# Moving each scale's chain of small steps, and the first work of the next stage, around the turns of a two-pass kernel

**Profiler page.** How to read it: one execution, slowest core, us unless ns; L and a number is a source line. 1 busy time by engine, 2 the same in 40 slices (tenths; PEclk the granted TensorE clock), 3 DMA queues, 4 the chain that set the end, 5 groups by cost and what they waited for, 6 DMA issues and landing times.

```text
span 3083.0 us, 63330 instructions
## 1 busy us (share of the span) xinstructions
PE 2921.4 (95%) x20790; PEld 2025.7 (66%) x20790; DVE 2716.7 (88%) x5906; ACT 2181.7 (71%) x4510; POOL 1879.6 (61%) x4658
## 2 busy tenths in 40 slices
PE   3999999999999999999999999999999999999984
PEld 2677777557777765677776667777755777776552
DVE  3788888889999989899998989999989999998975
ACT  1677767887777779677676977776788777777941
POOL 1577766437777753777776357777744777775342
PEclk9999999999999999999999999999999999999987
DMA  1011111002222210222221012222100222221024
GB/s 50 17 40 33 33 33 33 9 17 64 64 64 65 72 39 1 67 72 69 64 64 48 1 48 64 64 64 64 56 25 17 64 64 67 72 68 33 5 83 133
DMA packets 30939, 154.80 MB, mean 50 GB/s; under 512 B 6483, under 2 KB 6676, under 8 KB 30612
## 3 DMA queue, kind: packets, MB, share of 16 engines
q1 hardware_dynamic: 30612, 150.74, 17.5%
HBM read 76.06 MB, written 74.66 MB: 49 GB/s over the span
## 4 chain that ended last, share of the span: by engine, by line
POOL 44%; PE 32%; issue 17%; DVE 3%; ACT 2%; DMA 0%; POOLq 0%; SPq 0%; DVEq 0%
PE ps L1016 9%; PE ps L1065 8%; PE ps L941 5%; POOL eq L434 5%; POOL mo_x L387 5%; POOL mo_t L387 4%; POOL nxy L416 3%; POOL ninv L421 3%; POOL mo_x L380 3%; POOL ny L414 3%; POOL nxy L418 2%; POOL cinv L428 2%; PE ps L905 2%; POOL mo_t L372 1%; POOL n2c L402 1%
## 5 line engine op out<-in xcount | busy, mean ns | idle before, releaser
L941 PE MATMUL ps<-wfT,xn 97*112 97x384 f32 x1792 | 729.9, 515 | 3.4 <-DVE cosb L691 2.8
L1016 PE MATMUL ps<-tok,w1T 98*128 98x392 f16 x2880 | 615.1, 337 | 1.6 <-ACT turns L564 1.6
L505 ACT ACTIVATE sq<-ps 112x384 f32<-112x384 f32 x896 | 432.4, 490 | 212.9 <-PE ps L941 209.8
L757 DVE TENSOR_REDUCE hmax<-ps 128x1 f32<-128x392 f32 x720 | 393.7, 561 | 61.0 <-PE ps L1016 49.1
L1016 PEld LDWEIGHTS ps<-tok,w1T 98*128 98x128 f16 x2880 | 284.6, 99 | 203.9 <-issue 48.6
L941 PEld LDWEIGHTS ps<-wfT,xn 97*112 97x112 f32 x1792 | 275.9, 181 | 191.6 <-issue 54.4
L681 DVE TENSOR_REDUCE n<-sq 112x32 f32<-112x1536 f32 (+1 forms) x256 | 394.3, 1540 | 7.1 <-ACT sq L505 3.9
L561 ACT ACTIVATE turns<-ps,scale 128x1176 f32<-128x1176 f32 x240 | 367.9, 1533 | 43.0 <-DVE scale L777 38.7
L448 POOL CAST turns<-turns 128x392 f16<-128x392 f32 x240 | 169.3, 706 | 353.5 <-ACT turns L561 352.0
L472 ACT ACTIVATE xnT<-ps,mo_x 112x96 f32<-112x96 f32 x896 | 304.1, 447 | 68.8 <-POOL mo_x L389 68.8
L832 DVE SCALAR_TENSOR_TENSOR turns<-turns 128x1176 f16<-128x1176 f32 x240 | 333.5, 1390 | 0.0
(11 more groups left out here) (136 smaller groups left out, 6339.5 us busy)
## 6 DMA issues: line engine op xcount, KB each, us to landing
xbuf<-in_x SPq DMA_DIRECT2D x64, 588.0 KB, 4.7
out<-xbuf SPq DMA_DIRECT2D x64, 588.0 KB, 6.0
turns<-out SPq DMA_DIRECT2D x60, 588.0 KB, 6.3
out<-turns SPq DMA_DIRECT2D x60, 588.0 KB, 4.4
cst<-in_constants SPq DMA_DIRECT2D x1, 644.0 KB
tok<-in_L_ffn_W SPq DMA_DIRECT2D x2, 142.5 KB
wf<-in_L_conv_Wf SPq DMA_DIRECT2D x1, 144.0 KB
tok<-in_L_conv_Wv SPq DMA_DIRECT2D x1, 144.0 KB
```

The lines of the kernel that those rows point to most:

```text
L505: nc.scalar.activation(sq[:, t, :], bank(2 + t % 2, TN, D), ACT.Square).then_inc(f_sq, 1)
L757: v.tensor_reduce(o, bank(6 + u % 2, 128, HT), AX.X, ALU.max, apply_absolute_value=True)\
L941: mm(bank(2 + t % 2, TN, D), xn[:, k % 2, t * TN:(t + 1) * TN], wfT[:, :], start=True, stop=True)\
L1016: ins = mm(dst, w1T[:, c * 128:(c + 1) * 128], tok[:, bass.ds(place, 1), part, s * HT:(s + 1) * HT].rearrange("p a n -> p (a n)"), start=p ...
```

**Old kernel.**

- time, median of 3 runs: 3082.18 us (3080.43 to 3089.51)
- the profiled execution: time, span: 3084.92 us, 3083.0 us
- busy TensorE matmul (PE): 2921.4 us (95%)
- busy VectorE (DVE): 2716.7 us (88%)
- busy ScalarE (ACT): 2181.7 us (71%)
- busy GpSimd (POOL): 1879.6 us (61%)
- mean granted clock of TensorE: 0.974

**Computes.**

```python
x = x + conv_ref(_ln_c(x), Wf, bf, Wv, bv, Wp, bp, alpha, beta)   # clustering attention
t = to_tokens(x)
t = t + ffn_ref(_ln_t(t), W1, b1, W2, b2)

def quantize_groupwise(x):               # 5 groups of 6 images; the last 2 images stay zero
    gamma = max(abs(x[group]))
    xq[group] = clip(x[group] * 128 / (gamma + 1e-5), -128 + 1e-5, 128 - 1e-5)

def ffn_ref(x):
    h = quantize_groupwise(x @ sign(W1 - mean(W1)).T + b1)
    h = gelu(h)                          # exact
    return quantize_groupwise(h @ sign(W2 - mean(W2)).T + b2)
```

**Modification.** The up tiles swap their banks: even ones use 3 to 5, odd ones 0 to 2. With this the first up tile waits for the attention's use of banks 2 to 5 alone, and the wait for bank 0 stands behind it. VectorE takes the column maxima of the hidden values right after the group's last hidden tile, inside the pipeline. At the turn to the next attention TensorE waits only until Gelu has read all up tiles. The second scale's chain is taken from the pass's end and stands in the first step of the next group in which t is transposed (TensorE) and its statistics are taken (VectorE). Behind the last group, whose images take no part in the network, the chain keeps its place.

```diff
--- before.py
+++ after.py
@@ -557,7 +557,7 @@
 
                     reached(act, bh_ps, i + 1)
                     reached(act, b_lo, i - 2)
-                    h = 3 * (k % 2)
+                    h = 3 - 3 * (k % 2)
                     nc.scalar.activation(gel[:, k % 3, :].rearrange("p (c n) -> p c n", c=FC), ps[:, h:h + 3, 0:HT],
                                          ACT.Gelu, scale=scale[:, 0:1]).then_inc(b_gelu, 1)
                     reached(act, by_ps, i - 2)
@@ -629,8 +629,14 @@
             assert count[0] == DVE_ALL
 
 
-            def stats(s, b0):
-                def step(k, q, place, use):
+            def second_scale(g):
+                largest_of_row(2 * g, 1)
+                group_scale(2 * g, 1)
+
+            def stats(s, b0, g=0):
+                def step(k, q, place, use):
+                    if s == "t" and place == 0 and g > 0:
+                        second_scale(g)
                     done(dve, s + "_T", q)
                     done(dve, s + "_rstd", q - 2)
                     for t in range(T):
@@ -756,6 +762,9 @@
                         o = hmax[:, bass.ds(place * (2 * FC) + u, 1)]
                         v.tensor_reduce(o, bank(6 + u % 2, 128, HT), AX.X, ALU.max, apply_absolute_value=True)\
                             .then_inc(h_max, 1)
+                    if u1 == 2 * FC and place == GQ - 1:
+                        reached(dve, h_max, (q + 1) * (2 * FC))
+                        largest(hmax[:, :], 0, 128)
                 return step
 
             def largest(src, i, rows):
@@ -808,14 +817,12 @@
                          (R, 1, h_largest(2, 3), FFN), (A, 1, second_heads), (R, 1, h_largest(3, 5), FFN),
                          (X, 1, pooled), (M, 1, cosine), (X, 1, centers), (A, 1, residual(0)),
                          (R, 1, h_largest(5, 6), FFN), (A, 1, residual(1)), (X, 1, center_floor),
-                         (A, 0, maxima), (X, 1, q_scaled), (R, 0, stats("t", 6), FFN),
+                         (A, 0, maxima), (X, 1, q_scaled), (R, 0, stats("t", 6, g), FFN),
                          (R, 0, scaled(g, part), FINAL), (X, 1, q_placed), (M, 0, norms(0, TA)),
                          (X, 0, stats("x", 0)), (A, 0, masked), (R, 0, finish(part), FINAL)]
 
             def group(g, part):
                 pipeline(dve, g, part, attention(g, part))
-                reached(dve, h_max, g * (GQ * 2 * FC) + GQ * 2 * FC)
-                largest(hmax[:, :], 0, 128)
                 largest_of_row(2 * g + 1, 0)
                 group_scale(2 * g + 1, 0)
                 def first_chunk(k, i, place):
@@ -840,12 +847,11 @@
                 second_pass(dve, g, [(0, first_chunk), (4, y_largest), (1, low_parts)])
                 reached(dve, b_ymax, g * (2 * GQ) + 2 * GQ)
                 largest(ymax[:, :], 1, C)
-                largest_of_row(2 * g + 2, 1)
-                group_scale(2 * g + 2, 1)
 
             group(0, "first")
             for g in range(1, GROUPS):
                 group(g, "middle")
+            second_scale(GROUPS)
             pipeline(dve, GROUPS, "last", attention(GROUPS, "last"))
 
         @block.tensor
@@ -884,7 +890,8 @@
                     else:
                         done(pe, "t_done", q + 1 - k % 2)
                         reached(pe, h_max, q * (2 * FC))
-                        if isinstance(place, int) and place == 0 and not (isinstance(g, int) and g == 0):
+                        if place == 0 and g > 0:
+                            second_largest(g)
                             pe.wait_ge(g_eps, 2 * g)
                     for t in range(T):
                         if s == "x":
@@ -1047,15 +1054,21 @@
                 pe.wait_ge(g_row, n)
                 mm(bank(7, 128, 1, 128), ones[0:1, 0:128], gam[0:1, i, 1:2], start=True, stop=True).then_inc(g_all, 1)
 
+            def second_largest(g):
+                reached(pe, b_y, g * (2 * GQ))
+                column_to_row(2 * g, 1)
+                row_to_column(2 * g, 1)
+
             def group(g, part):
                 pipeline(pe, g, part, attention(g))
                 def up(k, i, place):
                     reached(pe, b_high, i - 1)
                     for c in range(FC):
-                        ins = hidden(bank(3 * (k % 2) + c, 128, HT), place, k % 2, c)
+                        ins = hidden(bank(3 - 3 * (k % 2) + c, 128, HT), place, k % 2, c)
                     ins.then_inc(bh_ps, 1)
                     if place == 0 and k == 0:
                         row_to_column(2 * g + 1, 0)
+                        done(pe, "q_done", g * GQ + (GQ - 1 + X))
 
                 def down(k, i, place):
                     reached(pe, b_lo, i + 1)
@@ -1067,19 +1080,17 @@
                     ins.then_inc(by_ps, 1)
 
 
-                done(pe, "q_done", g * GQ + (GQ - 1 + X))
+                reached(pe, h_max, g * (GQ * 2 * FC) + GQ * 2 * FC)
+                column_to_row(2 * g + 1, 0)
                 done(pe, "cos_done", g * GQ + (GQ - 1 + M))
                 done(pe, "t_done", g * GQ + (GQ - 1 + A))
-                reached(pe, h_max, g * (GQ * 2 * FC) + GQ * 2 * FC)
-                column_to_row(2 * g + 1, 0)
                 second_pass(pe, g, [(0, up), (3, down)])
-                reached(pe, b_y, g * (2 * GQ) + 2 * GQ)
-                column_to_row(2 * g + 2, 1)
-                row_to_column(2 * g + 2, 1)
+                reached(pe, b_high, g * (2 * GQ) + 2 * GQ)
 
             group(0, "first")
             for g in range(1, GROUPS):
                 group(g, "middle")
+            second_largest(GROUPS)
             pipeline(pe, GROUPS, "last", attention(GROUPS))
 
 
```

**Outcome.** Change in run time: -0.32%.

The kernel with the change takes 3074.63 us (median of 7 runs, 3071.95 to 3082.26); the kernel before, in runs on the same chip, 3083.96 us (7 runs, 3080.43 to 3094.05). The ratio is 0.9968, with a 95% interval of 0.9954 to 0.9982: about 9.3 us faster. Busy times, shares and the mean clock hardly move (0.974 to 0.976), so the page as a whole doesn't tell where the time went.

What follows compares the result with a forecast made beforehand. TensorE was taken to set the time around each turn, with the clock deciding the gain. Turns and pass starts summed as 2 x 3 + 0.2 + 2.2 = 8.4 us off 3082.2, so 3074 us, range 3064 to 3082.

Steps and rivals of the forecast that it cites:

- the clock at the turns: Turns to the next attention: a shorter hole may keep TensorE's clock up, gaining some 4 us in place of 1.7.
- The chain is moved, not shortened: Turn to attention: the second scale's chain follows features and maxima; transposes start about 3.8 us after the last down tile.
- A turn at the slow clock: First and third turns, clock at 0.50 before: 3 us gain taken each; the two full-clock turns 0.1 us each.
- the way to a slower kernel: Clock falls at the two fast turns, some 4 us each, and two pass starts: 3088 us; slower had chance 0.09.
- The start of a pass: TensorE's 0.69 us wait for the hidden maximum goes, less 0.25 us on VectorE: 0.45 times five, 2.2 us.
- The fifth turn: Last turn, behind the final group: keeps its old order, with no gain counted in the sum.

**Why the prediction was right, and where its terms were off.**

The main cause of the gain is TensorE's clock at the turns from a second pass to the next attention, not the work that was moved into the hole. Before, TensorE waited there for some 2.8 us with little to do, because the second scale's chain of small steps stood ahead of the features, the next attention's first matmuls; and at two of the four middle turns the granted clock went to 0.50 (1.2 GHz) for 10 us; each such turn with the attention behind it took 456.9 us, against 452.8 at a turn that kept 1.00 (2.4 GHz). With the change the features run in that hole, the clock falls for 3.5 us or not at all, and the four take 452.05, 453.83, 453.50 and 453.80 us: 6.3 us less in sum. That it is the clock was shown in the old order: with matmuls of constants in the waits, useless but enough to keep the clock up, the four turns lost 8.4 us and the kernel took 3071.4 us, with nothing overlapped. With both orders at full clock the new one is only 1.4 us shorter over four turns; so of the 6.3 us about 4.8 are clock. Over the six traces of this case the clock fell at 11 of the 16 middle turns without such matmuls, for 10 us each in the old order and 3.5 in the new one, and at none of the 8 with them.

These 6.3 us are half of what the profiled execution lost, 12.8 us: the passes with their starts took 3.3 us less, the stretch behind the fifth turn 4.4 less, the first attention 1.2 more. The medians differ by 9.3.

The forecast was 3074 us, the measurement 3074.63. What it named as deciding, the clock at the turns, did decide; that the number came out so close is partly luck, since terms that were off made up for each other.

- *The chain is moved, not shortened, and stands behind the maxima, so the transposes start about 3.8 us behind the last down tile.* Right: 3.53 us, with a wait of 1.05 us on TensorE while VectorE ends the maxima. At full clock they stood at 3.91 before, so 0.38 us is gained there, not the 0.1 of the forecast.
- *A turn at the slow clock gains some 3 us, one at full clock 0.1, in all 6.2 us.* The sum was right (6.3), its parts weren't, and that is luck. The two slow turns gained 4.90 and 3.33 us; the two fast ones lost 0.96 and 1.01, since they now have 3.5 us near half clock that they didn't have before. The forecast had named that loss only as the way to a slower kernel, with 4 us each (3088 us there; its own terms add up to about 3090). It is about 1 us because the fall comes later and lasts a third as long: the next eight feature records take 4.45 us in place of 3.01, 1.44 more, and 0.38 of it is gained back ahead of them. With three matmuls of constants in the wait inside the chain this loss goes too: the four turns fall by another 3.6 us, the kernel takes 3064.14 us.
- *The start of a pass gains 0.45 us, 2.2 us over five.* The size is fair: the scale of the hidden values comes 2.75 us sooner in sum, 0.33 to 0.40 us at four passes and some 1.3 at the first, where the clock fell later. TensorE's wait of 0.69 us went, and 0.33 of it came back in the wait before it (the forecast had 0.25). But it can't simply be added to the time. With the new pass start alone the kernel took 3085.05 us, ratio 1.0005 (0.9996 to 1.0014): 2.8 us were saved at the starts, all four turns fell to the slow clock, at a cost of 9.6 us, and the stretch behind the fifth turn happened to be 8.7 us shorter. With the new turn alone it took 3073.93 us, no worse than with both.
- *The fifth turn keeps its old order and adds nothing.* In the profiled executions the stretch from there to the end is 4.4 us shorter. With the same code there it took 147.9 us in one kernel and 156.55 in another, so this is no effect of the change that could be claimed.

What stays open is which turn is hit. Turns alike in code and in TensorE's idle time ended at 1.00 or at 0.50. With the pass start edited, some 110 us earlier, all four fell in place of two; but there is one trace of each kernel, so whether the edit did that, or another execution of the same kernel would differ as well, isn't shown. The Trainium skill, page "TensorE: Matmul & The Clock Gate", Part 1, says that the monitor behind the clock gate runs freely and isn't reset when a kernel starts. The traces fit that as far as they go, with 452.87 us and 457.47 us for the same second turn in the old order; the monitor itself is shown by no run here.

Left aside by the forecast and by all runs are the starts of the passes: the clock falls there in every trace, for 10 us at all five in both the kernel before and the changed one.

**What to carry to other kernels.**

Before counting what moving work into a wait saves, look at the granted clock behind that wait: here the clock cost 4.1 us at a turn and the overlap was worth 0.4. Matmuls of constants in TensorE's wait are a cheap test of that, and here a remedy too: without any change of order they took 8.4 us from the four turns, where reordering the chain took 6.3. The whole times of the two, 3071.4 and 3074.63 us, are too close to rank them; both together took 3064.14. Compare stretch by stretch rather than by whole times when the clock falls at some of several like places, for a gain in one place can be hidden by a change in another that wasn't touched.

**What the runs showed of the hardware.**

The clock fell although no single idle time was long: ahead of the first turn's 10 us at 0.50, TensorE had waits of 0.88, 0.88 and 0.57 us between down tiles and then 1.59 us. The second turn had the same waits (0.88, 0.88, 0.56 and 1.59 us) and kept 1.00, so they allow the fall and don't settle it. Once down, it stayed at 0.50 for those 10 us although TensorE was busy for 5.55 of the first 6 us and all of the next 4. In the changed kernel a fall that began with TensorE already back at work lasted about 3.5 us.
